# Layer 0 of a pairwise-product tower on eight cores: 780 pairs in seven chunks of 117 rows, against six chunks of 128 rows and one of twelve

## The chip, the cores and the metric

The kernel runs on one Trainium2 chip, on 8 of its cores, each with 128 of the 1024 samples. The metric is the device time of the slowest core in microseconds (us), from one launch; lower is better.

## The reference, cut to what matters

For each sample, 39 fields of 16 numbers are looked up in tables. Two layers follow: each takes products of pairs of fields, weighs them, and applies a ReLU. Then the sums over the 16 numbers go through a small MLP (208 to 512 to 256 to 1).

```python
z0 = jnp.einsum('bid,bjd->bdij', x0, x0).reshape(B, D, F0 * F0)      # 39 * 39 pairs
cur0 = jax.nn.relu(jnp.einsum('bdk,kl->bld', z0, W0))                # L = 128
next_h, direct0 = jnp.split(cur0, 2, axis=1)                         # 64 and 64
z1 = jnp.einsum('bid,bjd->bdij', x0, next_h).reshape(B, D, F0 * Fk)  # 39 * 64 pairs
cur1 = jax.nn.relu(jnp.einsum('bdk,kl->bld', z1, W1))
result = jnp.concatenate([direct0, cur1], axis=1)
return jnp.sum(result, axis=-1)
```

z0 is symmetric, so only 39 * 40 / 2 = 780 pairs are needed in layer 0, with the two weights of a pair added up.

## The kernel before, in words

A core has 2048 columns (128 samples times 16 numbers). They are worked in five batches b: two of 256 columns, three of 512. A pair of fields is one partition row of a tile; 128 such rows and 128 weight columns make one matmul that adds to `acc`, the sums of a batch. So layer 0 is 7 chunks per batch (`C0`), layer 1 is 20.

The chunks are handled in groups g of up to four tiles; the table `GROUPS` gives each g its (layer, batch, part), 35 groups in all. Layer 0 of a batch is part 0 (four tiles) and part 1 (three). For each group:

- `replicate(g)` on TensorE (PE): bf16 matmuls with 0/1 selections spread the field values to the rows of `rep` in PSUM. For part 0 of layer 0 it starts with `copy(b)`, whose result ScalarE (ACT) keeps as `x_copies`, the other factor.
- `product(g)` on VectorE (DVE), L367: `rep` times `x_copies` (layer 0) or `hidden` (layer 1) into slot g % 3 of `z`. Batches of 512 columns take two instructions (tiles 0 and 1, then the rest), the others one.
- `weigh(g)` on PE, L534: one float32 matmul per tile, which runs as two passes, each with its own weight load (two instructions in the profile).
- In layer 1 from g = 20 on, part of the tiles are split: ACT rounds `z` to float32r (`z_high`, L287), GpSimd (POOL) or DVE subtracts (`z_low`, L270, or the folded form, L381), and PE does three float32r matmuls (L550 to L552; two for a folded tile, L546 and L547) in place of the float32 one.

The weights of layer 0 arrive as two tensors `w0_a` and `w0_b` of 117 rows (`K0`), which DVE adds once (L402). `w1_high` and `w1_low` are made in the same way at g = 5 to 9 (ACT L282, DVE L354).

The order on PE is written by hand: `weigh(0)`, `weigh(1)`, ..., and ahead of tile j of group g stands `replicate(REP_AT[(g, j)])` where the table has such a key. `replicate(n)` waits for all of `product(n - 1)`, since there is one `rep`; it releases `product(n)`. On DVE the order is `product(g)`, the split work of g - 1, and then what tables hang on g: splitting gathered rows (`SPLIT_AFTER`), `sum_direct` (`DIRECT_AFTER`, L386), `sum_cur` (`CUR_AFTER`). On ACT it is `keep_copies`, `high(g)`, and `keep` of a finished batch (`KEEP_AT`). On POOL all 40 gathers (L253) come first, those of the last three quarters each after a count of products (`GATHER_AFTER`), and behind them the subtractions of L270.

The last tile of layer 1 (`FOLDED`) has 64 rows, so that its matmul has 64 weight rows; `replicate` of layer 1 works with four tiles of 32 rows.

Of the kernel before, what the change touches and what calls it, by code (L numbers as in the profile page):

```python
# [42 lines left out]
SHIFTS = FIELDS // 2 + 1  # L43
PER0 = P // FIELDS
C0 = -(-SHIFTS // PER0)
K0 = PER0 * FIELDS
# [71 lines left out]
REP_AT = {(2, 0): 2, (2, 1): 3, (3, 1): 4, (11, 0): 12, (12, 1): 13, (12, 3): 14, (13, 2): 15, (14, 2): 16, (15, 3): 17, (17, 0): 18, (18, 0): 19, (18, 3): 20, (19, 2): 21, (24, 3): 26, (25, 2): 27, (22, 3): 24, (23, 3): 25, (20, 2): 22, (21, 2): 23}  # L118
# [26 lines left out]
def program(nc, dense_t, ids, offsets, table, w0_a, w0_b, w1, sel_half, sel1_half, sel0, sel1,  # L145
            wt1, bt1, wt2, bt2, wt3, y):
    with ExitStack() as ctx:
# [9 lines left out]
        w0_sb, w0_t = sb("w0_sb", [K0, C0, L], F32), sb("w0_t", [K0, C0, L], F32)  # L157
# [19 lines left out]
        x_copies = sb("x_copies", [K0, COLS], F32)  # L177
# [24 lines left out]
        high_done, low_v_done, low_p_done = sem("high_done"), sem("low_v_done"), sem("low_p_done")  # L202
        hid_done, direct_done, cur1_done = sem("hid_done"), sem("direct_done"), sem("cur1_done")
# [18 lines left out]
        def copies(b):  # L222
            return acc[0:K0, BANK_COPY[b], 0:WIDTH[b]]

# [25 lines left out]
        @block.gpsimd  # L250
        def _(pool):
            def gather(q, turn):
                pool.indirect_dma_start(  # L253
                    out=gathered[:, q, turn, :], out_offset=None, in_=table,
                    in_offset=bass.IndirectOffsetOnAxis(ap=rows_at[:, q, turn:turn + 1], axis=0))\
                    .then_inc(rows_in[q + 1 if q else turn // HALF_TURNS], 16)

            pool.wait_ge(rows_known, 1)
            for q in range(QUARTERS):
                for turn in range(PER_LANE):  # L260
                    if q:
                        pool.wait_ge(prod_done, GATHER_AFTER[q][turn])
                    gather(q, turn)
            for g in range(N):
                for a, e, kind in split_of(g):
                    if kind == "p":


                        pool.wait_ge(high_done, units_to(g, "vpf", a))
                        pool.tensor_tensor(z_low[:, g % NZ, a:e, :], z[:, g % NZ, a:e, :],  # L270
                                           z_high[:, g % NZ, a:e, :].bitcast(F32), ALU.subtract)\
                            .then_inc(low_p_done, 1)

        @block.scalar
        def _(act):
# [24 lines left out]
            for g in range(N):  # L300
# [3 lines left out]
                if g == HIGH_W1_AT:  # L304
                    for p in range(PAIRS):
# [22 lines left out]
        def _(dve):  # L328
# [28 lines left out]
            def product(g):  # L357
                layer, b, part = GROUPS[g]
                rows, width = (P if layer else K0), WIDTH[b]
# [5 lines left out]
                other = (hidden if layer else x_copies)[0:rows, cols(b)]  # L365
                for a, e in pieces(g):
                    nc.vector.tensor_tensor(z[0:rows, g % NZ, a:e, 0:width], rep[0:rows, a:e, 0:width],  # L367
                                            over_tiles(other, e - a), ALU.mult).then_inc(prod_done, 1)

            def low(g):  # L370
                for a, e, kind in split_of(g):
                    if kind == "v":
                        dve.wait_ge(high_done, units_to(g, "vpf", a))
# [3 lines left out]
                    if kind == "f":  # L377

                        dve.wait_ge(high_done, units_to(g, "vpf", a))
                        folded = z_high[HID:P, g % NZ, a, :]  # L380
                        nc.vector.tensor_tensor(folded, z[HID:P, g % NZ, a, :], folded.bitcast(F32), ALU.subtract)\  # L381
                            .then_inc(low_v_done, 1)

# [49 lines left out]
        def _(pe):  # L433
# [7 lines left out]
            def copy(b):  # L441
# [7 lines left out]
                if b < HALVES:  # L449
                    from_half(copies(b).rearrange("p (d b) -> p d b", d=D), b, C0, K0).then_inc(copies_made, 1)  # L450
                    return
                pe.wait_ge(sel_in, 32)
                nc.tensor.matmul(copies(b), sel0_sb[:, C0, 0:K0], x_parts[:, b - HALVES, :],
# [56 lines left out]
            def weigh(g):  # L510
# [9 lines left out]
                if layer and b == 0:  # L520
                    pe.wait_ge(w1_in[part], 16)
                if split and g == FIRST_SPLIT:
                    pe.wait_ge(w1_low_done, PAIRS)
                passes = []
                for j in whole:
# [3 lines left out]
                    if layer == 0:  # L529
                        k, w = K0, w0_sb[:, GROUP * part + j, :]  # L530
# [5 lines left out]
                for a, e, kind in split:  # L536
                    if kind == "p":
                        pe.wait_ge(low_p_done, units_to(g, "p", a))
                    else:
# [15 lines left out]
            FIRST_SPLIT = next(g for g in range(N) if split_of(g))  # L555
# [35 lines left out]

def layout():
    shifts = list(range(1, SHIFTS - 1)) + [0, SHIFTS - 1]
    pair_a, pair_b = np.full((K0, C0), FIELDS * FIELDS), np.full((K0, C0), FIELDS * FIELDS)
# [3 lines left out]
    for at, s in enumerate(shifts):  # L598
        c, r = divmod(at, PER0)
        for j in range(FIELDS):  # L600
            i = (j + s) % FIELDS
            pair_a[r * FIELDS + j, c] = i * FIELDS + j
            if s:
                pair_b[r * FIELDS + j, c] = j * FIELDS + i
            sel0[rows_of_field[i], c, r * FIELDS + j] = 1
    for r in range(PER0):
        for j in range(FIELDS):
            sel0[rows_of_field[j], C0, r * FIELDS + j] = 1
# [63 lines left out]
```

## Time and profile before

| | before |
|---|---|
| median of 3 runs | 144.68 us (144.66 to 144.82) |
| the profiled execution's own time | 144.48 us |
| span of its slowest core (core 2) | 142.7 us; the eight cores 141.4 to 142.7 |
| PE busy | 123.7 us, 87% |
| DVE busy | 90.6 us, 64% |
| POOL busy | 67.8 us, 48% |
| ACT busy | 31.6 us, 22% |

The time of the profiled execution holds 1.8 us more than the span from first to last instruction. Busy time says which engine has most to do; where an engine waits, and for whom, is read from the chain of waits and from the order of instructions in time. All rows are of core 2.

### The profile page before, as it was taken

The page shows a single profiled execution, that of the slowest core. Times are in us where ns is not written, and L with a number is a line of the kernel's source. Part 1 is how long each engine was busy: PE and PEld are TensorE (multiplying, and loading weights), DVE is VectorE, ACT ScalarE, POOL GpSimd, SP SyncE. Part 2 cuts the span into 40 slices and gives each one's busy share as a digit, 9 for nine tenths or more (in the row PEclk, how much of TensorE's full clock was granted, in tenths as well). Part 3 has the DMA queues.
Part 4 walks back from the last instruction along what each step waited for, and adds up shares of the span by engine and source line. Part 5 has one row for each costly group of instructions (what it writes and reads, how often), then busy time and mean ns, then how long its engine had stood idle before and what let it go on. Part 6 is the DMA issues. An engine that isn't in the chain of part 4 may idle for free.

```text
span 142.7 us, 1338 instructions; the slowest of 8 cores (141.4 to 142.7 us)
## 1 busy us (share of the span) xinstructions
PE 123.7 (87%) x501; PEld 68.0 (48%) x501; DVE 90.6 (64%) x106; ACT 31.6 (22%) x52; POOL 67.8 (48%) x57
## 2 busy tenths in 40 slices
PE   0081679699999999999999899799999999999984
PEld 0020458366675753464443355355434544556572
DVE  0006354357998489398768689839798688965040
ACT  3000100820301100310101470260027324223031
POOL 0578732156546457253546973462037656665000
PEclk9999555999999999999999999999999999999999
DMA  4792936700000000000000000000000000000000
GB/s 25 206 271 34 247 70 150 223 12 5 5 9 3 6 5 7 9 2 2 5 5 5 5 0 0 0 5 0 0 0 0 0 0 0 0 0 0 5 2 0
DMA packets 3996, 4.71 MB, mean 33 GB/s; under 512 B 1611, under 2 KB 2524, under 8 KB 3990
## 3 DMA queue, kind: packets, MB, share of 16 engines
q1 hardware_dynamic: 2710, 4.30, 11.6%
q0 software_dynamic: 1280, 0.33, 3.0%
q8 instruction: 4, 0.07, 0.2%
q14 instruction: 2, 0.02, 0.0%
HBM read 4.63 MB, written 0.00 MB: 32 GB/s over the span
## 4 chain that ended last, share of the span: by engine, by line
PE 74%; DVE 8%; POOL 6%; issue 5%; DMA 4%; ACT 1%; SPq 0%; DVEq 0%; POOLq 0%
PE acc L534 46%; DVE z L367 5%; POOL gathered L253 4%; PE acc L550 4%; PE acc L552 4%; PE acc L551 4%; PE rep L437 3%; PE rep L476 3%; PE rep L491 3%; DMA offsets_sb<-offsets 2%; DMA gathered<-table,rows_at 2%; PE rep L460 2%; POOL z_low L270 2%; PE acc L582 1%; PE acc L547 1%
## 5 line engine op out<-in xcount | busy, mean ns | idle before, releaser
L534 PE MATMUL acc<-z,w_sb 128*128 128x256 f32 (+4 forms) x218 | 82.8, 512 | 1.3 <-DVE z L367 1.3
L253 POOL DMA_INDIRECT gathered<-table,rows_at x40 | 39.9, 997 | 39.1 <-DVE z L367 27.1
L367 DVE TENSOR_TENSOR z<-rep,hidden 128x1024 f32<-128x1024 f32 x40 | 47.5, 1217 | 13.2 <-PE rep L491 8.0
L534 PEld LDWEIGHTS acc<-z,w_sb 128*128 128x128 f32 (+2 forms) x218 | 40.4, 197 | 24.5 <-issue 16.7
L270 POOL TENSOR_TENSOR z_low<-z,z_high 128x1024 fp32r<-128x1024 f32 (+1 forms) x13 | 27.7, 2134 | 24.1 <-ACT z_high L287 24.0
L367 DVE TENSOR_TENSOR z<-rep,x_copies 117x1024 f32<-117x1024 f32 (+2 forms) x16 | 16.9, 1087 | 16.7 <-PE rep L437 6.6
L287 ACT ACTIVATE z_high<-z 128x1024 fp32r<-128x1024 f32 (+1 forms) x16 | 14.0, 894 | 42.8 <-DVE z L367 42.8
L550 PE MATMUL acc<-z_high,w_high 128*128 128x512 f32 x23 | 13.8, 602 | 0.0
L559 PE MATMUL rep<-sel_half_sb 128*128 128x512 bf16 x8 | 3.4, 598 | 7.7 <-DMA sel_half_sb<-sel_half 7.7
L278 ACT ACTIVATE x_copies<-acc 117x512 f32<-117x512 f32 (+1 forms) x5 | 2.6, 511 | 30.6 <-PE acc L437 23.2
L552 PE MATMUL acc<-z_low,w_high 128*128 128x512 f32 x23 | 9.1, 394 | 0.0
L551 PE MATMUL acc<-z_high,w_low 128*128 128x512 f32 x23 | 9.0, 392 | 0.0
L491 PE MATMUL rep<-x_parts,sel_sb 32*128 32x512 bf16 x60 | 5.9, 384 | 1.5 <-DVE z_high L381 0.9
L491 PEld LDWEIGHTS rep<-x_parts,sel_sb 32*128 32x128 bf16 x60 | 1.5, 90 | 11.8 <-DVE z L367 7.4
L437 PE MATMUL rep<-x_half,sel_half_sb 128*128 128x256 bf16 x28 | 5.2, 346 | 1.3 <-issue 1.3
L550 PEld LDWEIGHTS acc<-z_high,w_high 128*128 128x128 f32 x23 | 4.3, 189 | 3.9 <-issue 2.8
L296 ACT ACTIVATE hidden<-acc 64x512 f32<-64x512 f32 (+1 forms) x5 | 2.5, 496 | 15.8 <-PE acc L534 15.8
L551 PEld LDWEIGHTS acc<-z_high,w_low 128*128 128x128 f32 x23 | 4.3, 189 | 2.8 <-issue 2.4
L476 PE MATMUL rep<-x_parts,sel_sb 128*128 128x512 bf16 x21 | 5.5, 380 | 0.0
L559 PEld LDWEIGHTS rep<-sel_half_sb 128*128 128x128 bf16 x8 | 1.0, 138 | 9.4 <-DMA sel_half_sb<-sel_half 7.7
L402 DVE TENSOR_TENSOR w_sb<-w_sb,w_t 117x896 f32<-117x896 f32 x1 | 1.1, 1091 | 6.6 <-DMA w_t<-w_b 6.6
L552 PEld LDWEIGHTS acc<-z_low,w_high 128*128 128x128 f32 x23 | 4.3, 188 | 1.0
(48 smaller groups left out, 66.1 us busy)
## 6 DMA issues: line engine op xcount, KB each, us to landing
w_sb<-w SPq DMA_DIRECT2D x5, 256.0 KB
gathered<-table,rows_at POOLq DMA_INDIRECT x40
sel_half_sb<-sel_half SPq DMA_DIRECT2D x1, 512.0 KB, 6.0
wt_sb<-wt SPq DMA_DIRECT2D x1, 512.0 KB
w_sb<-w_a SPq DMA_DIRECT2D x1, 409.5 KB
w_t<-w_b SPq DMA_DIRECT2D x1, 409.5 KB
sel_sb<-sel SPq DMA_DIRECT2D x1, 256.0 KB
wt_cur<-wt SPq DMA_DIRECT2D x1, 256.0 KB
```

The source lines that it names most:

```text
L253: pool.indirect_dma_start(out=gathered[:, q, turn, :], out_offset=None, in_=table, in_offset=bass.IndirectOffsetOnAxis(ap=rows_at[:, q, tu ...
L270: pool.tensor_tensor(z_low[:, g % NZ, a:e, :], z[:, g % NZ, a:e, :], z_high[:, g % NZ, a:e, :].bitcast(F32), ALU.subtract)\
L287: nc.scalar.activation(z_high[:, g % NZ, a:e, :], z[:, g % NZ, a:e, :], ACT.Copy)\
L367: nc.vector.tensor_tensor(z[0:rows, g % NZ, a:e, 0:width], rep[0:rows, a:e, 0:width], over_tiles(other, e - a), ALU.mult).then_inc(prod_do ...
L437: last = nc.tensor.matmul(out, sel_half_sb[:, place, sel, 0:rows], half_of(x_half[:, half, :], place), start=(place == 0), stop=(place == ...
L476: last = nc.tensor.matmul(rep[:, j, :], sel0_sb[:, c, :], x_parts[:, b - HALVES, :], start=True, stop=True)
L491: last = nc.tensor.matmul(rep[:, j, :], sel1_sb[rows, part, :], x_parts[rows, b - HALVES, :], start=True, stop=True)
L534: last = nc.tensor.matmul(out, w, z[0:k, slot, j, 0:width], start=(part == 0 and j == whole[0]), stop=(final and not split and j == whole[ ...
L550: nc.tensor.matmul(out, w1_high[:, part, j, :], z_high[:, slot, j, :], start=False, stop=False)
L551: nc.tensor.matmul(out, w1_low[:, part, j, :], z_high[:, slot, j, :], start=False, stop=False)
L552: last = nc.tensor.matmul(out, w1_high[:, part, j, :], z_low[:, slot, j, :], start=False, stop=end)
L559: nc.tensor.matmul(rep[:, GROUP - 1, :], sel_half_sb[:, 0, 0, :], sel_half_sb[:, 0, 0:QCOLS // P, :].rearrange("k c m -> k (c m)"), start= ...
```

## The change

Layer 0 gets another layout of its 780 pairs: chunks 1 to 6 hold 128 pairs each (768), chunk 0 holds the other 12, in rows 0 to 11. A matching (`hosts()`) gives each pair to one of its two fields, so that row r always hosts field r % 39. `x_copies`, `w0_sb`, `w0_t` and the products now have 128 rows. The count of chunks (7), of groups and of selection matmuls stays.

Chunk 0 is weighed in another way. In batches 0 and 1 (256 columns) its float32 matmul takes 32 rows of weights and of `z`. In batches 2 to 4 (512 columns) it is a new kind "o" of split: ACT writes the rounded chunk to rows 0 to 31 and again to rows 64 to 95 of `z_high`, DVE writes the remainder to rows 32 to 63 (`low_over`, ahead of everything else that follows `product(g)`), and PE does one float32r matmul of 96 rows against `w0_over`, which has the rounded weights twice and their remainder. This matmul comes last in its group (g = 12, 18, 25) and not first. `w0_over` is made at g = 5, by two instructions of ACT and one of DVE.

```diff
-SHIFTS = FIELDS // 2 + 1
 PER0 = P // FIELDS
-C0 = -(-SHIFTS // PER0)
-K0 = PER0 * FIELDS
+FULL0 = FIELDS * (FIELDS + 1) // 2 // P
+C0 = FULL0 + 1
+OVER = FIELDS * (FIELDS + 1) // 2 - FULL0 * P
...
     layer, b, part = GROUPS[g]
+    if layer == 0 and b >= 2 and part == 0:
+        return [(0, 1, "o")]
     if layer == 0 or b < 2:
         return []
...
-        w0_sb, w0_t = sb("w0_sb", [K0, C0, L], F32), sb("w0_t", [K0, C0, L], F32)
+        w0_sb, w0_t = sb("w0_sb", [P, C0, L], F32), sb("w0_t", [P, C0, L], F32)
+        w0_over = sb("w0_over", [PARTS * BLOCK, L], F32R)
...
             def high(g):
                 for a, e, kind in split_of(g):
                     act.wait_ge(prod_done, products_to(g, e - 1))
+                    if kind == "o":
+
+                        over = z[0:BLOCK, g % NZ, a, :]
+                        nc.scalar.activation(z_high[0:BLOCK, g % NZ, a, :], over, ACT.Copy).then_inc(high_done, 1)
+                        nc.scalar.activation(z_high[2 * BLOCK:3 * BLOCK, g % NZ, a, :], over, ACT.Copy)\
+                            .then_inc(over_done, 1)
+                        continue
...
                 if g == HIGH_W1_AT:
+                    act.wait_ge(w0_summed, 1)
+                    for row in (0, BLOCK):
+                        nc.scalar.activation(w0_over[row:row + BLOCK, :], w0_sb[0:BLOCK, 0, :], ACT.Copy)\
+                            .then_inc(w0_high_done, 1)
                     for p in range(PAIRS):
                         w1_high_piece(p)
...
+            def low_over(g):
+                for a, e, kind in split_of(g):
+                    if kind == "o":
+                        dve.wait_ge(high_done, units_to(g, "vpfo", a))
+                        nc.vector.tensor_tensor(z_high[BLOCK:2 * BLOCK, g % NZ, a, :], z[0:BLOCK, g % NZ, a, :],
+                                                z_high[0:BLOCK, g % NZ, a, :].bitcast(F32), ALU.subtract)\
+                            .then_inc(low_o_done, 1)
...
             for g in range(N):
                 product(g)
+                low_over(g)
                 if g:
                     low(g - 1)
                 if g in SPLIT_AFTER:
                     split(SPLIT_AFTER[g])
+                if g == HIGH_W1_AT:
+                    dve.wait_ge(w0_high_done, 1)
+                    nc.vector.tensor_tensor(w0_over[2 * BLOCK:3 * BLOCK, :], w0_sb[0:BLOCK, 0, :],
+                                            w0_over[0:BLOCK, :].bitcast(F32), ALU.subtract).then_inc(w0_over_done, 1)
...
                     if layer == 0:
-                        k, w = K0, w0_sb[:, GROUP * part + j, :]
+                        k = P if GROUP * part + j else BLOCK
+                        w = w0_sb[0:k, GROUP * part + j, :]
...
+                        if kind == "o":
+                            pe.wait_ge(over_done, units_to(g, "o"))
+                            pe.wait_ge(low_o_done, units_to(g, "o"))
+                            last = nc.tensor.matmul(out, w0_over[:, :], z_high[0:PARTS * BLOCK, slot, j, :],
+                                                    start=False, stop=end)
+                            continue
```

In `REP_AT` five keys change, (12, 1) and (12, 3) to (12, 2) and (12, 0), (18, 0) and (18, 3) to (18, 1) and (18, 0), (25, 2) to (25, 3), which leaves each replication behind the same count of matmuls of its group.

PE around `weigh(12)` before (L476 with three matmuls is `replicate(13)`, the L460 rows are `replicate(14)` and `replicate(15)`):

```order
L534 MATMUL acc<-z,w_sb 128x512
L476 MATMUL rep<-x_parts,sel_sb 128x512 x3
L534 MATMUL acc<-z,w_sb 128x512 x2
L460 MATMUL rep<-x_half,sel_half_sb 128x256 x4
L534 MATMUL acc<-z,w_sb 128x512 x3
L460 MATMUL rep<-x_half,sel_half_sb 128x256 x4
L534 MATMUL acc<-z,w_sb 128x512
```

And with the change (L508 and L492 are the same replications, L570 is the float32 matmul):

```order
L570 MATMUL acc<-z,w_sb 128x512
L508 MATMUL rep<-x_parts,sel_sb 128x512 x3
L570 MATMUL acc<-z,w_sb 128x512 x2
L492 MATMUL rep<-x_half,sel_half_sb 128x256 x4
L584 MATMUL acc<-z_high,w_over 128x512
L570 MATMUL acc<-z,w_sb 128x512 x2
L492 MATMUL rep<-x_half,sel_half_sb 128x256 x4
L570 MATMUL acc<-z,w_sb 128x512
```

Ahead of `replicate(14)` nothing is removed; behind it one of three float32 matmuls has become the one of L584.

DVE at the same place before, from `product(12)` to `product(13)`, with `sum_direct(0)` between them:

```order
L367 TENSOR_TENSOR z<-rep,hidden 128x4x256
L367 TENSOR_TENSOR z<-rep,x_copies 117x1024 x2
L386 TENSOR_REDUCE top_dir<-direct 64x16
L367 TENSOR_TENSOR z<-rep,x_copies 117x1024
L367 TENSOR_TENSOR z<-rep,x_copies 117x512
```

And with the change:

```order
L386 TENSOR_TENSOR z<-rep,hidden 128x4x256
L386 TENSOR_TENSOR z<-rep,x_copies 128x1024 x2
L407 TENSOR_TENSOR z_high<-z,z_high 32x512
L413 TENSOR_REDUCE top_dir<-direct 64x16
L386 TENSOR_TENSOR z<-rep,x_copies 128x1024
L386 TENSOR_TENSOR z<-rep,x_copies 128x512
```

The subtraction stands between `product(12)` and `product(13)`, ahead of the sum.

## Rows read from the trace of the kernel before

**Rows 1.** The page: busy us and share of the engines; chain of waits by engine.
```profile
PE 123.7 (87%) x501; PEld 68.0 (48%) x501; DVE 90.6 (64%) x106; ACT 31.6 (22%) x52; POOL 67.8 (48%) x57
...
PE 74%; DVE 8%; POOL 6%; issue 5%; DMA 4%; ACT 1%; SPq 0%; DVEq 0%; POOLq 0%
```

**Rows 2.** Chain that ended last: start us, us, what; matmul spacing around 83 us.
```profile
82.73 0.23 PE acc L551
...
83.89 1.72 PE acc L534 x4
```

**Rows 3.** Groups by form: busy us, mean ns; prices of small instructions.
```profile
L287 ACT ACTIVATE z_high<-z 128x512 fp32r<-128x512 f32 x6 | 3.4, 621 | 3.6 <-DVE z L367 3.6
L354 DVE TENSOR_TENSOR w_low<-w_sb,w_high 128x512 fp32r<-128x512 f32 x5 | 3.4, 681 | 0.0
L381 DVE TENSOR_TENSOR z_high<-z,z_high 64x512 fp32r<-64x512 f32 x3 | 2.7, 908 | 1.3 <-ACT z_high L287 1.2
```

**Rows 4.** Timeline at groups 12 to 15: start us, us, engine, line, operation.
```profile
49.71 2.36 DVE L367 TENSOR_TENSOR z<-rep,x_copies 117x1024 f32<-117x1024 f32 x2 [1.90 <-PE rep L476]
...
51.98 0.56 DVE L386 TENSOR_REDUCE top_dir<-direct 64x16 f32<-64x256 f32 x1
...
52.98 1.82 DVE L367 TENSOR_TENSOR z<-rep,x_copies 117x1024 f32<-117x1024 f32 x2 [0.44 <-PE rep L476]
...
54.86 0.29 PE L460 MATMUL rep<-x_half,sel_half_sb 32*128 32x256 bf16 x4 [0.20 <-DVE z L367]
```

**Rows 5.** Chain that ended last, from group 13 to group 20.
```profile
55.15 2.77 PE acc L534 x6
...
75.69 1.24 DVE z L367
...
77.19 0.94 POOL gathered L253
...
79.48 2.37 POOL z_low L270
...
81.90 0.39 PE rep L491 x4
```

**Rows 6.** Timeline of DVE at group 19.
```profile
72.77 1.82 DVE L367 TENSOR_TENSOR z<-rep,x_copies 117x1024 f32<-117x1024 f32 x2 [1.24 <-issue]
```

**Rows 7.** Timeline at groups 25 to 28.
```profile
102.37 2.36 DVE L367 TENSOR_TENSOR z<-rep,hidden 128x1024 f32<-128x1024 f32 x2 [0.94 <-PE rep L491]
...
104.64 1.04 DVE L386 TENSOR_REDUCE top_cur<-cur 128x32 f32<-128x512 f32 x1
...
105.02 0.40 PE L491 MATMUL rep<-x_parts,sel_sb 32*128 32x512 bf16 x4
...
105.59 2.35 DVE L367 TENSOR_TENSOR z<-rep,hidden 128x1024 f32<-128x1024 f32 x2
...
108.12 0.39 PE L491 MATMUL rep<-x_parts,sel_sb 32*128 32x512 bf16 x4
```

**Rows 8.** Timeline of PE at groups 7 to 10; those with 43.09 hold a 64-row matmul.
```profile
40.94 1.99 PE L534 MATMUL acc<-z,w_sb 128*128 128x256 f32 x8
42.87 0.29 PE L460 MATMUL rep<-x_half,sel_half_sb 32*128 32x256 bf16 x4
43.09 2.38 PE L534 MATMUL acc<-z,w_sb 128*128 128x256 f32 x8
45.40 0.40 PE L460 MATMUL rep<-x_half,sel_half_sb 32*128 32x256 bf16 x8
```

**Rows 9.** Timeline at the start: groups 0 to 2, and DVE before them.
```profile
11.32 1.09 DVE L402 TENSOR_TENSOR w_sb<-w_sb,w_t 117x896 f32<-117x896 f32 x1 [6.58 <-DMA w_t<-w_b]
...
12.98 0.27 DVE L342 CAST parts<-gathered 128x80 bf16<-128x80 f32 x1 [0.57 <-DMA gathered<-table,rows_at]
...
27.73 0.70 PE L534 MATMUL acc<-z,w_sb 117*128 117x256 f32 x2 [1.32 <-DVE z L367]
```

**Rows 10.** Stretches of core 2; columns: busy by engine, PEclk (granted clock), DMA share, GB/s.
```profile
20.10:25.60 5.50, 5.50 (x20) 4.40 (x19) 2.62 (x6) 0.03 (x1) 0.96 (x1) 0.61 0.64 132
```

More of the change, by code:

```diff
@@ L222, in copies @@
         def copies(b):
-            return acc[0:K0, BANK_COPY[b], 0:WIDTH[b]]
+            return acc[:, BANK_COPY[b], 0:WIDTH[b]]
         @block.sync
@@ L358, in product @@
                 layer, b, part = GROUPS[g]
-                rows, width = (P if layer else K0), WIDTH[b]
+                width = WIDTH[b]
                 dve.wait_ge(rep_done, g + 1)
@@ L364, in product @@
                     dve.wait_ge(main_done, g - NZ + 1)
-                other = (hidden if layer else x_copies)[0:rows, cols(b)]
+                other = (hidden if layer else x_copies)[:, cols(b)]
                 for a, e in pieces(g):
-                    nc.vector.tensor_tensor(z[0:rows, g % NZ, a:e, 0:width], rep[0:rows, a:e, 0:width],
+                    nc.vector.tensor_tensor(z[:, g % NZ, a:e, 0:width], rep[:, a:e, 0:width],
                                             over_tiles(other, e - a), ALU.mult).then_inc(prod_done, 1)
@@ L521, in weigh @@
                     pe.wait_ge(w1_in[part], 16)
+                if split and g == FIRST_OVER:
+                    pe.wait_ge(w0_high_done, 2)
+                    pe.wait_ge(w0_over_done, 1)
                 if split and g == FIRST_SPLIT:
@@ L553, in weigh @@
                 last.then_inc(main_done, 1)
-            FIRST_SPLIT = next(g for g in range(N) if split_of(g))
+            FIRST_OVER = next(g for g in range(N) if split_of(g))
+            FIRST_SPLIT = next(g for g in range(N) if split_of(g) and GROUPS[g][0])
             pe.wait_ge(sel_half_in, 16)
@@ L589, in _, with hosts, place @@
             last.then_inc(mlp_mm, 1)
+def hosts():
+    room = [FULL0 * (PER0 + (f < P - PER0 * FIELDS)) + (f < OVER) for f in range(FIELDS)]
+    held = [[] for _ in range(FIELDS)]
+    def place(pair, asked):
+        for f in pair:
+            if f in asked:
+                continue
+            asked.add(f)
+            if len(held[f]) < room[f]:
+                held[f].append(pair)
+                return True
+            for other in held[f]:
+                if place(other, asked):
+                    held[f].remove(other)
+                    held[f].append(pair)
+                    return True
+        return False
+    for s in range(FIELDS // 2 + 1):
+        for f in range(FIELDS):
+            assert place((f, (f + s) % FIELDS), set())
+    return held
 def layout():
-    shifts = list(range(1, SHIFTS - 1)) + [0, SHIFTS - 1]
-    pair_a, pair_b = np.full((K0, C0), FIELDS * FIELDS), np.full((K0, C0), FIELDS * FIELDS)
+    pair_a, pair_b = np.full((P, C0), FIELDS * FIELDS), np.full((P, C0), FIELDS * FIELDS)
     rows_of_field = [[f // PER_LANE * BLOCK + i * PER_LANE + f % PER_LANE for i in range(PARTS)] for f in range(FIELDS)]
@@ L597, in layout @@
     sel_half, sel1_half = np.zeros((P, HALVES, C0 + 1, P)), np.zeros((P, PAIRS + 1, P))
[L598 to L608, printed above, removed]
+    for f, pairs in enumerate(hosts()):
+        rows = range(f, P, FIELDS)
+        sel0[rows_of_field[f], C0, f::FIELDS] = 1
+        places = [(r, c + 1) for c in range(FULL0) for r in rows] + [(f, 0)]
+        for (r, c), (i, j) in zip(places, pairs):
+            other = j if i == f else i
+            pair_a[r, c] = f * FIELDS + other
+            if other != f:
+                pair_b[r, c] = other * FIELDS + f
+            sel0[rows_of_field[other], c, r] = 1
     for lane in range(LANES):
```

18 lines of the change are left out of this document (10 added, 8 removed).

## Prediction

> **What bounds the kernel now.** First the busy times and the chain of waits by engine [rows 1]: PE is busy for 87% of the span and holds 74% of the chain that ended last, so time taken from PE counts, unless another engine holds PE just behind the place. DVE and POOL hold 8% and 6%; where they do is what decides here, because the change touches PE at a handful of places. So next come the chain in order of time [rows 2, 5], for what a matmul costs and for the waits between g = 12 and g = 20, then the timeline around the groups that the change edits: g = 12 [rows 4], g = 25 [rows 7], and the start, g = 0 to 2 [rows 9, 10]. The last view is a place where a matmul of fewer than 128 rows stands among full ones [rows 8].
>
> **The gross gain.** Four passes of float32 matmul take 1.72 us, so one 512-column matmul is 2 x 0.43 = 0.86 us; one float32r pass adds 0.23 us [rows 2]. Each "o" matmul so saves 0.86 - 0.23 = 0.63 us of PE, and there are three: 1.89 us. All three are the last matmul of their group, behind a replication. What of it arrives is read place by place.
>
> **g = 12.** PE starts `replicate(14)` at 54.86, after 0.20 us of waiting for DVE's `product(13)`; DVE itself waited 0.44 us for `replicate(13)` before that product [rows 4]. The new subtraction goes into this gap. Its price is that of a 128 x 512 subtraction with both inputs in SBUF, 0.68 us [rows 3]; consecutive DVE instructions overlap by some 0.09 us (104.64 + 1.04 against 105.59) [rows 7], so 0.59 are added. The sum that began at 51.98 begins at 52.57 and ends at 53.13; `product(13)` can start 0.09 before that end, at 53.04 to 53.06, against 52.98 [rows 4]. So `replicate(14)` is 0.08 late. ACT's first copy of the chunk is released by the first half of `product(12)` (49.71 + 1.2 = 50.9) and takes 0.62 [rows 3, 4], so it is done before 51.98 and nobody waits for it; the second (to about 52.2) and the subtraction are done long before PE comes to the "o" matmul behind 54.86. From 55.15 on PE runs six instructions in 2.77 us to `replicate(15)` [rows 5], and here 0.63 go. Sum at this place: -0.63 + 0.08 = -0.55. What follows (ACT's `hidden`, `product(16)`) is released by that PE work and moves with it.
>
> **g = 18.** The "o" matmul stands behind `replicate(20)`. But the chain leaves PE there: `replicate(20)` releases `product(20)` at 75.69; its first half releases a gather on POOL at 77.19, a second gather follows, then `z_low` at 79.48 for 2.37 us, and PE starts `replicate(22)` at 81.90 only when that is done [rows 5]. None of this contains the matmul that is shortened. PE waits longer there instead; this place gives 0. On DVE the subtraction (0.59) lies in the 1.24 us of slack before `product(19)` [rows 6].
>
> **g = 25.** Behind `replicate(27)` PE would reach `replicate(28)` at 105.02 - 0.63 = 104.39, but it needs `product(27)`, which ends at 102.37 + 2.36 = 104.73. DVE then makes `sum_cur` (104.64) and `product(28)` at 105.59, with no idle time, so `product(28)` does not move, and ends at 105.59 + 2.35 = 107.94. `replicate(29)`, at 108.12 now, can start at 108.00 [rows 7]. This place gives -0.12. The subtraction (0.59) delays `product(26)` by 0.2, which the 0.94 us that DVE waits before `product(27)` take up.
>
> **g = 0 and 2.** Here chunk 0 stays float32 and gets 32 rows; the columns are what they were. [Rows 8] price a switch of row count: eight float32 passes of 256 columns take 42.87 - 40.94 = 1.93 us among 128-row ones, and 45.40 - 43.09 = 2.31 us where two of them have 64 rows, 0.38 more. At g = 0 the 32-row matmul stands between 128-row ones just so, and PE is busy without a gap from 20.10 to 25.60 [rows 10], so +0.38. The granted clock there is 0.61 on the mean, half speed (1.2 GHz) for much of it; the switch may cost double, and then the work pushed past the rise of the clock runs at full speed (2.4 GHz), which gives about half back. I keep 0.38. At g = 2 PE has waited for DVE before chunk 0 and replicates with 32-row tiles right behind it [rows 9], so there is one switch less: -0.1, from the 0.22 us between starts that each 32-row replication takes (43.09 - 42.87) [rows 8].
>
> The page "TensorEngine Tiling (Array Packing)" of the Trainium skill, Key Properties, speaks against this edit: a change of tiling mode drains the engine. The page "TensorE: Matmul & The Clock Gate" of the same skill, in its table of what matters for a kernel, says that a single matmul with K = 32 takes the time of K = 128. By the first the +0.38 stands, as the 64-row rows have it; by the second alone the sum would lose this term.
>
> **The loads.** Two weight tensors grow from 117 to 128 rows, 9%. DVE waits 6.58 us for them, adds them at 11.32, and then waits another 0.57 us for gathered rows [rows 9]. 9% of the 6.58 are 0.6, which this slack covers, so 0 is taken; 9% of all of 11.32 us is 1.0, so the upper end is +0.45, and the lower is 0, as the gathers stay. The "w0_over" instructions at g = 5 (two of ACT, one of DVE, each under 0.68) lie in idle time. Products of 128 in place of 117 rows cost the same, as time goes by columns.
>
> **Sum.** -0.55 + 0 - 0.12 + 0.38 - 0.1 = -0.39 us, against this execution's 144.48: 144.09. The median of the runs shown is 0.20 higher, 144.68; so 144.29, or 0.27% faster. About 0.2%, 0.29 us, is what a measurement of this kernel can tell from no change; the forecast is barely beyond it.
>
> **Rivals.**
> 1. *A matmul of few rows costs nothing extra.* For it: same columns, same passes. Against: the 0.38 of [rows 8]. The time: -0.55 - 0.12 = -0.67, 144.0.
> 2. *The gain at g = 12 turns into a DVE wait.* The three 64-row subtractions take 2.7 us together, against 0.68 each for a larger one, so at least one was stretched, to as much as 2.7 - 2 x 0.68 = 1.34 [rows 3]; if the new one takes that, or starts late because ACT does, `replicate(14)` is 0.7 late and the 0.63 are used up. Against: POOL runs gathers at that time, no subtraction. Or the 96-row matmul is a switch as well (0.2 to 0.38). Sum near 0: 144.7.
> 3. *Slower: the switch to 32 rows dominates.* Price 0.76 at half clock at g = 0 if nothing comes back, and another 0.38 or more at g = 2: with two such places the cost passes the 0.67 gained and needs 0.96 to be seen as slower. At 0.76 + 0.6 = 1.36 the sum is +0.7: 145.4. For it: g = 0 does run at half clock [rows 10]. Against: at g = 2 PE has just been idle.
> 4. *All three gains arrive* (POOL and DVE are not what holds PE at 81.90 and 105 to 108): -1.89 + 0.08 + 0.28 = -1.53, 143.2. Against: the waits stand in the chain [rows 5].
>
> **Chances.** The sum as worked 0.57 (its own range 144.0 to 144.6, with some 0.35 of it beyond the 0.2%), rival 1 0.11, rival 2 0.14, rival 3 0.13, rival 4 0.05. So faster 0.35 + 0.11 + 0.05 = 0.51; within 0.2% 0.22 + 0.14 = 0.36; slower 0.13. The range takes in rival 1 and 2 and the loads' upper end, and leaves out rival 4 and most of rival 3: 143.8 to 145.0.
>
> **What would show it.** At g = 12, `product(13)` about 0.1 us later relative to `product(12)`, and `replicate(15)` some 2.15 us behind the end of `replicate(14)`, against 2.77. At g = 18 and 20, a PE wait that is 0.6 us longer ahead of `replicate(22)`, with POOL's `z_low` as releaser. At g = 25, `replicate(29)` following `replicate(28)` in 3.2 us, more than the 3.10 of now. At g = 0, 14 float32 passes that take longer than now, with a gap behind the second. The forecast is wrong if the 32-row matmul shows no gap, if DVE's subtraction takes over 1 us, or if PE no longer waits for POOL at `replicate(22)`.

## The result, and the profile after it

The changed kernel takes 147.20 us (median of 4 executions, 146.09 to 147.47), the kernel before 144.67 us (4 executions on the same chip, 143.88 to 144.82): 1.0172 times as long, 95% interval [1.0117, 1.0226]. The forecast, 144.3 us with 143.8 to 145.0, missed in size and in sign.

In experiments 3, 4 and 5 one execution each took about 164 us, with the granted clock of one die's four cores at 0.81 to 0.90; the medians include these, the ratios leave them out.

The profiled execution of the changed kernel is its shortest, 146.09 us. From the list of its cores (span, mean granted TensorE clock):

```profile
core 3: 144.3 us, clock 1.000
core 4: 141.9 us, clock 0.964
```

Before, the eight cores lay between 141.4 and 142.7 us, mean 142.05. Here the mean is 142.94, and core 3 stands out. In the other four executions that were recorded the slowest core has 145.2 to 145.7 us at a mean clock of 0.941, and the mean over the cores is 143.67. In the kernel before no core has a clock below 0.964 in any of its executions beside these runs. The difference of the medians divides accordingly: the mean over the cores rises by 143.67 - 142.05 = 1.62, and the slowest core stands 1.78 above it in place of 0.65, another 1.13; less the 0.20 by which the median of before lies over its profiled execution, this is 2.55 us, against 2.53 measured. The 0.65 is one execution. In the 54 executions of the kernel before that were run beside the experiments the slowest core stands 0.99 above the mean, so rather 0.8 than 1.13 of the spread belong to the change.

The page of the changed kernel (busy times, the chain by engine), which answers to [rows 1]:

```profile
PE 123.3 (85%) x498; PEld 67.2 (47%) x498; DVE 93.1 (65%) x110; ACT 35.9 (25%) x60; POOL 67.6 (47%) x57
...
PE 61%; DVE 16%; issue 10%; DMA 5%; POOL 4%; ACT 2%; SPq 1%; DVEq 0%; POOLq 0%
```

PE is busy for 0.4 us less and holds only 61% of the chain, against 74%. What is gone from PE has become waits.

To find the place, each core was cut at starts of ACT instructions that every kernel has: the copies of x that it keeps for each of the five batches (at g = 0, 2, 12, 18 and 25), `hidden` of batch 2, the last `cur`, and the output. Means over the eight cores, us; the last column is experiment 1, the change without its 32-row matmuls:

```
stretch                          before  changed  128 rows
to the copies at g=0              15.46   15.41   14.97
to those at g=2 (g=0, 1)           9.41   10.50    8.94
to those at g=12                  23.31   23.30   23.41
to hidden of batch 2              10.39   10.07   10.07
to the copies at g=18              8.60    8.60    8.59
to those at g=25                  27.43   27.41   27.42
to the last cur                   40.15   40.06   40.05
to the output (last MLP)           5.48    5.78    5.78
to the end                         1.82    1.81    1.80
span                             142.05  142.94  141.04
```

The g = 12 and g = 25 gains are there (-0.32, -0.09), g = 18 gives nothing (-0.02), and two places cost: the start, +1.09 on the mean, and the last MLP, +0.30.

**The start.** The chain of the changed kernel shows the 14 float32 passes of g = 0 and 1 as one piece (start us, us, what), here on core 3:

```profile
20.01 6.18 PE acc L570 x14
```

Over the eight cores this piece takes 5.30 to 6.36 us (mean 5.79); before it took 3.77 to 5.17 (4.70). The reason is in the clock. Stretches of 1 us of PE on core 6 of the changed kernel (window, length, busy with count, granted clock, DMA share, GB/s):

```profile
23.00:24.00 1.00, 1.00 (x4) 0.50 0.44 14
24.00:25.00 1.00, 1.00 (x4) 0.50 0.60 28
25.00:26.00 1.00, 1.00 (x7) 0.94 0.51 152
```

0.50 is the lower of PE's two levels, 1.2 GHz; it reaches 2.4 GHz only after 25. On core 2 of the kernel before, the latest there, it does so in the microsecond before:

```profile
23.00:24.00 1.00, 1.00 (x4) 0.50 0.38 23
24.00:25.00 1.00, 1.00 (x5) 0.82 0.81 137
25.00:26.00 1.00, 1.00 (x10) 1.00 0.95 207
```

The same view of core 0 of the kernel that has the new layout but 128 rows throughout (experiment 2):

```profile
19.00:20.00 1.00, 1.00 (x5) 0.50 0.14 17
20.00:21.00 1.00, 1.00 (x5) 0.65 0.00 0
21.00:22.00 1.00, 1.00 (x6) 1.00 0.93 231
```

A second sign of the clock is how long a float32 weight load takes. Groups by form, weight loads (line, engine, operation, names, shapes, count | busy us, mean ns | idle), first core 6 of the changed kernel between 24 and 25 us, then core 0 of the other between 21 and 22:

```profile
L570 PEld LDWEIGHTS acc<-z,w_sb 128*128 128x128 f32 x3 | 1.0, 338 | 0.3
```

```profile
L568 PEld LDWEIGHTS acc<-z,w_sb 128*128 128x128 f32 x5 | 1.0, 190 | 0.1
```

338 ns at 1.2 GHz, 190 ns at 2.4 GHz. This sign is the safer one: in the changed kernel the records of cores 3, 5 and 7 show a granted clock of 1.00 for the whole span, yet their loads take 337 ns in these microseconds. By the loads the clock rises between 21.3 and 24.3 us before, and between 23.6 and later than 25 after.

**g = 12.** Timeline of core 3 (start us, us, engine, line, operation, [idle before it <- releaser]), which answers to [rows 4]:

```profile
51.39 2.36 DVE L386 TENSOR_TENSOR z<-rep,x_copies 128x1024 f32<-128x1024 f32 x2 [1.90 <-PE rep L508]
...
53.77 0.68 DVE L407 TENSOR_TENSOR z_high<-z,z_high 32x512 fp32r<-32x512 f32 x1
...
54.49 0.58 DVE L413 TENSOR_REDUCE top_dir<-direct 64x16 f32<-64x256 f32 x1
...
54.99 1.80 DVE L386 TENSOR_TENSOR z<-rep,x_copies 128x1024 f32<-128x1024 f32 x2
...
56.85 0.29 PE L492 MATMUL rep<-x_half,sel_half_sb 32*128 32x256 bf16 x4 [0.51 <-issue]
57.07 0.50 PE L584 MATMUL acc<-z_high,w_over 96*128 96x512 f32 x1
...
59.22 0.29 PE L492 MATMUL rep<-x_half,sel_half_sb 32*128 32x256 bf16 x4
```

`product(13)` begins 3.60 us after `product(12)`, against 52.98 - 49.71 = 3.27 before: 0.33 late, and PE waits 0.51 in place of 0.20. PE goes from `replicate(14)` to `replicate(15)` in 2.37 us; before it was 0.62 more. Gain 0.62, given back 0.31.

**g = 18 to 22.** Timeline of PE, first core 2 of the kernel before (`replicate(22)`), then core 3 of the changed kernel, which answers to the last of [rows 5]:

```profile
81.90 0.39 PE L491 MATMUL rep<-x_parts,sel_sb 32*128 32x512 bf16 x4 [0.39 <-POOL z_low L270]
```

```profile
79.47 0.40 PE L523 MATMUL rep<-x_parts,sel_sb 32*128 32x512 bf16 x4 [0.32 <-DVE z L386]
...
83.24 0.40 PE L523 MATMUL rep<-x_parts,sel_sb 32*128 32x512 bf16 x4 [0.60 <-POOL z_low L278]
```

The last is `replicate(22)`: POOL's `z_low` still releases it. The one ahead of it, `replicate(21)`, waits as well, for `product(20)`.

**g = 25.** Timeline of core 3, which answers to [rows 7]:

```profile
103.71 2.36 DVE L386 TENSOR_TENSOR z<-rep,hidden 128x1024 f32<-128x1024 f32 x2 [0.56 <-PE rep L523]
...
105.98 1.04 DVE L413 TENSOR_REDUCE top_cur<-cur 128x32 f32<-128x512 f32 x1
...
106.12 0.40 PE L523 MATMUL rep<-x_parts,sel_sb 32*128 32x512 bf16 x4 [0.32 <-DVE z L386]
...
109.34 0.39 PE L523 MATMUL rep<-x_parts,sel_sb 32*128 32x512 bf16 x4
```

`replicate(28)` waits for `product(27)`, and `replicate(29)` comes 3.22 us behind it, against 3.10.

### The profile page after: what moved, and what is told of

Same layout as the page of the kernel before. It is cut to its first block, busy times and chain, and to the rows that moved or that the text cites. A ratio compares the mean times of both kernels' runs of the same rounds, so it can differ in the third digit from the quotient of the medians.

```text
span 144.3 us, 1348 instructions; the slowest of 8 cores (141.9 to 144.3 us)
## 1 busy us (share of the span) xinstructions
PE 123.3 (85%) x498; PEld 67.2 (47%) x498; DVE 93.1 (65%) x110; ACT 35.9 (25%) x60; POOL 67.6 (47%) x57
## 4 chain that ended last, share of the span: by engine, by line
PE 61%; DVE 16%; issue 10%; DMA 5%; POOL 4%; ACT 2%; SPq 1%; DVEq 0%; POOLq 0%
PE acc L570 35%; DVE z L386 10%; DMA w_t<-w_b 5%; PE acc L592 4%; PE acc L594 4%; PE acc L593 4%; PE rep L469 3%; PE rep L523 3%; POOL gathered L261 3%; PE rep L492 2%; PE rep L508 2%; POOL z_low L278 2%; PE acc L625 1%; DVE top_cur L413 1%; PE acc L589 1%
## 5 line engine op out<-in xcount | busy, mean ns | idle before, releaser
L570 PE MATMUL acc<-z,w_sb 128*128 128x256 f32 (+2 forms) x212 | 81.0, 513 | 1.3 <-DVE z L386 1.3
L570 PEld LDWEIGHTS acc<-z,w_sb 128*128 128x128 f32 (+1 forms) x212 | 39.5, 198 | 23.7 <-issue 16.0
L386 DVE TENSOR_TENSOR z<-rep,x_copies 128x1024 f32<-128x1024 f32 (+2 forms) x16 | 16.9, 1084 | 16.0 <-PE rep L469 6.0
L286 ACT ACTIVATE x_copies<-acc 128x512 f32<-128x512 f32 (+1 forms) x5 | 2.6, 511 | 31.5 <-issue 13.5
L508 PE MATMUL rep<-x_parts,sel_sb 128*128 128x512 bf16 x21 | 5.5, 380 | 0.0
L492 PE MATMUL rep<-x_half,sel_half_sb 32*128 32x256 bf16 x48 | 3.4, 276 | 2.0 <-DVE z L386 1.5
L469 PE MATMUL acc<-x_half,sel_half_sb 128*128 128x256 bf16 x4 | 1.0, 341 | 4.6 <-DVE x_half L369 4.6
```

Of the source, the lines that this page charges most:

```text
L386: nc.vector.tensor_tensor(z[:, g % NZ, a:e, 0:width], rep[:, a:e, 0:width], over_tiles(other, e - a), ALU.mult).then_inc(prod_done, 1)
L469: last = nc.tensor.matmul(out, sel_half_sb[:, place, sel, 0:rows], half_of(x_half[:, half, :], place), start=(place == 0), stop=(place == ...
L492: return nc.tensor.matmul(rep[:, j, 0:WIDTH[b]].rearrange("p (d b) -> p d b", d=D), sel1_half_sb[rows, sel, :], half_of(x_half[rows, b, :] ...
L508: last = nc.tensor.matmul(rep[:, j, :], sel0_sb[:, c, :], x_parts[:, b - HALVES, :], start=True, stop=True)
L570: last = nc.tensor.matmul(out, w, z[0:k, slot, j, 0:width], start=(part == 0 and j == whole[0]), stop=(final and not split and j == whole[ ...
```

## The experiments

Two theories of the loss at the start stood against each other first. A: the 32-row matmul of the first chunk costs it. B: the wider loads, the data or the new work (splits, ACT, DVE) do.

**1. All matmuls of chunk 0 with 128 rows, the rest of the change kept.**

```diff
-                        k = P if GROUP * part + j else BLOCK
+                        k = P
```

> The changed kernel, but chunk 0 is weighed with all 128 rows in batches 0 and 1 (k = P); the added rows are zero, the result is the same. Theory A (the 32-row matmul at the start is the loss: switches of row count while the clock is low, and a later rise of the clock): the stretch from the first x_copies to the second falls from a mean of 10.5 us over the cores (9.4 before) back to about 9.4, no core comes out at a granted clock of 0.94, and the time is about 144.6 to 145.0, as what remains is -0.3 at g = 12, -0.1 at g = 25 and +0.3 in the tail. Theory B (the loss is in the new layout or the loads, not in the row count): the stretch stays at 10.5 and the time near 147.

Measured 144.67 us (143.67 to 146.23), ratio to before 0.9993 [0.9963, 1.0024]. The 14 passes take 3.67 to 4.96 us, mean 4.25. The 2.5 us are gone with this one line; zeros in the added rows cost nothing.

**2. The new layout alone: no "o" matmuls, the order of before, 128 rows.**

```diff
-    if layer == 0 and b >= 2 and part == 0:
-        return [(0, 1, "o")]
...
-REP_AT = {... (12, 2): 13, (12, 0): 14, ... (18, 1): 19, (18, 0): 20, ... (25, 3): 27, ...}
+REP_AT = {... (12, 1): 13, (12, 3): 14, ... (18, 0): 19, (18, 3): 20, ... (25, 2): 27, ...}
```

> The new layout alone: six chunks of 128 and one of 12 rows, each weighed as a full float32 matmul, no kind o in groups 12, 18 and 25. Theory A: the same as before in every stretch, 144.7. Theory B: near 147. Theory on the tail (ACT's first mlp1 comes 0.3 us later in the changed kernel because its program is 8 instructions longer): from the last cur to y 5.48 us here, as before, and 5.78 in the run with all of kind o.

Measured 144.57 us (144.29 to 145.02), 0.9983 [0.9959, 1.0008]. The mean time up to the first copies is 14.86 us against 15.46: the wider loads cost nothing.

**3. The layout and the 32 rows at g = 0 and 2, nothing else.**

```diff
-                        k = P
+                        k = P if GROUP * part + j or b >= HALVES else BLOCK
```

> The new layout with 32 rows for chunk 0 in batches 0 and 1 only, no kind o; g = 12, 18 and 25 as before. Theory A: first x_copies to second 10.5 us, some cores at a granted clock of 0.94, time 146.5 to 147.5. Theory B: as the layout alone. If kind o was the loss: 144.7.

Measured 147.63 us (4 executions, 147.51 the shortest), without an interval, beside 144.90 for before. So the two 32-row matmuls alone bring all of it back. From the copies at g = 0 to those at g = 2 it takes 11.07 us. Its 14 passes take 5.39 to 6.57 us, and seven of eight cores reach 2.4 GHz only after 25 us. The chain of core 1 has

```profile
19.48 6.57 PE acc L568 x14
```

The traces hold a second cost. Stretches of core 1 of this kernel (window, length, busy with counts of PE, PEld, DVE, ACT, POOL, granted clock, DMA share, GB/s):

```profile
27.00:28.00 1.00, 0.30 (x3) 0.02 (x1) 0.66 (x1) 0.96 (x4) 0.00 (x0) 1.00 0.45 152
28.00:29.00 1.00, 0.38 (x5) 0.35 (x6) 0.56 (x1) 0.95 (x4) 0.17 (x1) 1.00 0.02 8
29.00:30.00 1.00, 1.00 (x8) 0.66 (x4) 0.52 (x1) 1.00 (x3) 0.78 (x1) 0.83 0.00 0
30.00:31.00 1.00, 1.00 (x4) 0.73 (x4) 0.71 (x1) 1.00 (x3) 0.02 (x1) 0.50 0.13 8
...
33.00:34.00 1.00, 1.00 (x8) 0.62 (x6) 0.28 (x1) 0.00 (x0) 0.14 (x1) 0.96 0.10 7
```

PE is busy for 0.30 and 0.38 of two microseconds, where it waits for DVE before g = 2, and at 30 us the clock is back at 1.2 GHz for over three. This happens on cores 1, 3 and 4: they take 24.65 us from g = 2 to 11, the others 23.4 on the mean. The mean clock of cores 1 and 3 over the span is then 0.941, the value that the slowest core of the changed kernel has in every execution but the profiled one.

**4. The kernel before, with 32 rows in its very first float32 matmul.** It leaves out rows 32 to 116 of the first chunk of batch 0.

```diff
-                        k, w = K0, w0_sb[:, GROUP * part + j, :]
+                        k = K0 if g or j else BLOCK
+                        w = w0_sb[0:k, GROUP * part + j, :]
```

> The kernel before, with only the first float32 matmul of g = 0 cut to 32 rows (rows 32 to 116 of that chunk are left out of the sums of batch 0). Theory A: first x_copies to second rises from 9.4 to 10.3 us or more and the time to 146 or more from this one edit. Theory B: 144.7.

Measured 147.07 us against 144.90, 1.0141 [1.0084, 1.0198]. One matmul cut to 32 rows makes the old kernel about 2 us slower, with none of the new layout in it. From the copies at g = 0 to those at g = 2 it takes 10.89 us, against 9.41. The second cost of experiment 3 is not there. The clock rises as late, but does not fall again, though PE waits as long for DVE before g = 2. Stretches of PE on core 5 (window, length, busy with count, granted clock, DMA share, GB/s):

```profile
27.00:28.00 1.00, 1.00 (x7) 0.60 0.65 266
28.00:29.00 1.00, 0.66 (x6) 1.00 0.00 0
29.00:30.00 1.00, 0.03 (x1) 1.00 0.00 0
30.00:31.00 1.00, 1.00 (x7) 1.00 0.00 0
```

Every core takes 23.25 to 23.62 us from g = 2 to 11. Here g = 2 has all its rows, in experiment 3 it has 32.

**5. The layout, and 64 rows in the first float32 matmul.**

```diff
-                        k = P
+                        k = P if g or j else HID
```

> The new layout, no kind o, chunk 0 of batch 0 with 64 rows (128 rows everywhere else). Theory A1 (what costs is the switch away from 128 rows, whatever the count): first x_copies to second 10.4 us or more, time 146 or more, as with 32 rows. Theory A2 (what costs is how little of the array the matmul occupies): in between, 9.5 to 10.2 us, time 145 to 146. Against both: 9.1 us, 144.6.

Measured 145.94 us against 144.68, 1.0096 [1.0059, 1.0133]; 14 passes in 5.12 to 6.57 us, mean 6.01, and 10.69 us between the copies. 64 rows delay the rise as well, which is nearer to theory A1 than to A2, though the time stays just under the 146 that A1 asked for.

**11. 32 rows in the first matmul of g = 2 alone** (on top of kernel 6 below).

```diff
-                        k = P
+                        k = BLOCK if g == 2 and j == 0 else P
```

> 128 rows for chunk 0 at g = 0 and 32 rows at g = 2 alone, sum_direct(0) at g = 11, 8 warm-up matmuls. By the traces so far g = 2 gains 0.1 us where the clock stays up (second to third x_copies 23.15 in place of 23.25), so 144.2. Theory F (few rows at g = 2, right after a wait of 1.3 us, make the clock fall again in some cores near 30 us): some cores have 24.6 in that stretch, a granted clock of 0.94, and the time is 0.5 us or more above 144.3.

Measured 144.68 us against 144.95, 0.9971 [0.9946, 0.9997]. From g = 2 to 11 its undisturbed cores take 23.14 us, kernel 6's 23.25: the -0.1 of the prediction. Where the clock has risen early, the place g = 2 costs nothing. Where it has risen late this is open. In the profiled executions only cores 1 and 3 of experiment 3, with a late rise and a fall, have a mean clock of 0.941. Such a core (0.941 or 0.942) is found in four of five executions of the changed kernel, in the three of experiment 3 at 147.5 to 147.7 us and in one of four of kernel 9; all three kernels have 32 rows at g = 0 and at g = 2. There is none in those of experiments 4 and 5 (seven executions besides the two of 164 us), which have few rows at g = 0 alone, and none where g = 0 has all its rows. So the few rows at g = 2 seem to matter behind a late rise; no run has them with a late rise of another origin.

**9 and 10. Twice the warm-up matmuls**, in the changed kernel and in kernel 6, to have the clock up before g = 0.

```diff
-WARM_UP = 8
+WARM_UP = 16
```

> The changed kernel as it is, with 16 in place of 8 warm-up matmuls ahead of the first copy, in time in which PE waits for gathered rows. Theory C (the 32-row matmul costs mostly because it stands where TensorE runs at half clock and holds the clock there longer): where the clock is full before g = 0, the 32-row matmul costs 0.4 us at most, first x_copies to second falls from 10.5 to 7.5 or less, and the time is under 144.5. Theory S (the switches of row count themselves cost over 1 us): the stretch stays 1 us above what the partner run below has. If the added matmuls do not bring the clock up or it falls again: first x_copies to second stays at 10 to 11 and the time near 147.

> 128 rows for chunk 0 in batches 0 and 1, sum_direct(0) at g = 11, and 16 warm-up matmuls: the partner without the 32-row matmuls. Theory C: first x_copies to second about 0.4 us below the run before, 7.1, time 142 to 143, which beats both kernels. If the clock does not come up: 144.3, as with 8.

Kernel 9: 148.59 us (147.88 to 148.90), 1.0266 [1.0234, 1.0298]. Kernel 10: 145.54 us (143.11 to 146.07, 4 executions), without an interval; its shortest lies below all 13 executions of before beside it (144.22 to 145.84), so whether the added matmuls help there is open. Both forecasts, under 144.5 and 142 to 143, missed. But the two kernels price the switch with the clock already up. Timeline of PE, core 1 of kernel 9 and core 0 of kernel 10:

```profile
17.33 0.83 PE L469 MATMUL rep<-x_half,sel_half_sb 128*128 128x256 bf16 x6 [1.32 <-DVE z L386]
18.09 3.48 PE L570 MATMUL acc<-z,w_sb 32*128 32x256 f32 x14
```

```profile
17.64 0.83 PE L469 MATMUL rep<-x_half,sel_half_sb 128*128 128x256 bf16 x6 [1.32 <-DVE z L386]
18.30 3.19 PE L570 MATMUL acc<-z,w_sb 128*128 128x256 f32 x14
```

The block takes 3.48 - 3.19 = 0.29 us more, and it begins 0.76 in place of 0.66 behind the start of the replications ahead of it. From that start to the end of the block it is 4.24 against 3.85: at 2.4 GHz the 32-row matmul costs 0.39 us. At 1.2 GHz only an estimate can be had: the starts of two passes of 128 rows lie 0.427 apart, 14 of them make 5.98, and the longest block of experiments 3 to 5 is 6.57, 0.59 more. So the switch itself costs what [rows 8] said, and half as much again at half clock, not double; the rest of the loss is the late rise.

Why kernel 9 is slower nevertheless is seen on core 7, slowest in each of its executions:

```profile
19.64 1.46 PE L469 MATMUL rep<-x_half,sel_half_sb 128*128 128x256 bf16 x6 [3.31 <-issue]
```

PE stands for 3.31 us before these, as `product(0)` comes late there, and g = 0 and 1 then take 12.64 us, on the other cores from 7.06. On cores 2 and 6 the clock is up for g = 0 and 1 and falls at 25 us, and they take 25.77 and 26.00 us from g = 2 to 11; core 4 of kernel 10, with 128 rows, falls there too (24.66). A fall needs neither a late rise nor few rows. Some cores end at 138.4 us and one at 146.6; the kernel's time is the last.

**6. The sum moved.** `sum_direct(0)` goes from behind `product(12)` to behind `product(11)` (on top of kernel 1), to test what holds the rest of the gain at g = 12.

```diff
-DIRECT_AFTER = {12: 0, 13: 1, 19: 2, 25: 3, 31: 4}
+DIRECT_AFTER = {11: 0, 13: 1, 19: 2, 25: 3, 31: 4}
```

> The changed kernel with 128 rows for chunk 0 in batches 0 and 1, and sum_direct(0) moved from g = 12 to g = 11, so that only the new subtraction stands between product(12) and product(13) on DVE. If the 0.3 us that g = 12 fell short of 0.63 were DVE's subtraction plus sum: third x_copies to the hidden of batch 2 falls from 10.07 us to about 9.76, that is 0.63 below the 10.39 of the kernel before. If PE itself was short there (a switch of row count around the 96-row matmul): it stays near 10.07, or falls by no more than 0.1.

Timeline of core 0:

```profile
50.87 0.68 DVE L407 TENSOR_TENSOR z_high<-z,z_high 32x512 fp32r<-32x512 f32 x1
...
51.75 1.82 DVE L386 TENSOR_TENSOR z<-rep,x_copies 128x1024 f32<-128x1024 f32 x2 [0.20 <-PE rep L508]
...
53.63 0.29 PE L492 MATMUL rep<-x_half,sel_half_sb 32*128 32x256 bf16 x4 [0.20 <-DVE z L386]
```

DVE is idle again before `product(13)`, PE waits the 0.20 of before, and the stretch takes 9.76 us: all of 0.63 gained. Measured 144.33 us (143.71 to 145.06) against 144.68, 0.9957 [0.9936, 0.9979]: it and kernel 11, which is built on it, are the only ones here whose interval lies below that of no change.

**7 and 8. POOL's wait at replicate(22) taken away**, with "o" (on kernel 1) and without (on kernel 2): group 20 loses its split into float32r passes, so no `z_low(20)` is made on POOL.

```diff
-    if g < 20:
+    if g < 21:
```

> The changed kernel with 128 rows for chunk 0 in batches 0 and 1, and the splitting of layer 1 begins at g = 21 in place of 20, so that PE does not wait for POOL's z_low(20). Theory P (the gain of g = 18 is lost in that wait): the stretch from the hidden of batch 2 to the last x_copies, 36.02 us in every run so far, falls by some 0.6 us more than in the run without kind o that has the same edit. Rival: the gain is lost elsewhere, and both runs change alike.

> The partner of the run before: the layout alone, without kind o, splitting of layer 1 from g = 21. The float32 form costs PE 0.34 us more for the two tiles of g = 20, and the wait of 0.4 us ahead of replicate(22) goes: the stretch from hidden to the last x_copies stays within 0.2 of 36.02.

Kernel 7: 144.49 us, 0.9990 [0.9975, 1.0005]; kernel 8: 145.07, 1.0022 [1.0000, 1.0044]. From `hidden` of batch 2 to the copies at g = 25 they take 8.60 + 27.14 = 35.74 and 8.60 + 27.37 = 35.97 us: 0.23 of the 0.63 arrive when POOL is out of the way. PE on core 0 of kernel 7 shows where the next 0.3 are:

```profile
74.08 1.88 PE L570 MATMUL acc<-z,w_sb 128*128 128x512 f32 x4
...
76.28 0.39 PE L523 MATMUL rep<-x_parts,sel_sb 32*128 32x512 bf16 x4 [0.32 <-DVE z L386]
```

`replicate(21)` waits 0.32 for `product(20)`. The remainder, under 0.1, was not traced.

**12. A longer program on ACT.** Six spare copies in idle time at g = 5, on kernel 2. The theory: the last MLP is later because ACT has 60 instructions in place of 52.

```diff
+                    for i in range(6):
+                        nc.scalar.activation(spare[:, i, :], w0_sb[0:BLOCK, 0, :], ACT.Copy)
```

> The layout alone, no kind o, with six spare instructions on ACT at g = 5 (a 32 x 128 copy into a buffer that nobody reads), so that ACT has 60 as in the changed kernel. Theory L (the 0.3 us of the tail come with the length of ACT's program): from the last cur to y 5.78 us, as in the changed kernel. Rival (they come with kind o, its semaphores or buffers): 5.48.

One execution, 145.81 us. The last MLP takes 5.78 us, kernel 2's 5.48. Timelines at the end, first the kernel before (core 2), then the changed kernel (core 3), then kernel 12 (core 2):

```profile
136.97 1.16 PE L576 MATMUL rep<-top_cur,wt_cur 128*128 128x128 f32 x8 [0.50 <-DVE top_cur L421]
...
137.56 0.75 ACT L319 ACTIVATE mlp<-rep,bt_sb 128x128 f32<-128x128 f32 x2 [1.49 <-PE rep L576]
```

```profile
138.21 1.16 PE L619 MATMUL rep<-top_cur,wt_cur 128*128 128x128 f32 x8 [0.50 <-DVE top_cur L453]
...
139.11 0.63 ACT L338 ACTIVATE mlp<-rep,bt_sb 128x128 f32<-128x128 f32 x2 [1.79 <-PE rep L619]
```

```profile
136.02 1.16 PE L620 MATMUL rep<-top_cur,wt_cur 128*128 128x128 f32 x8 [0.50 <-DVE top_cur L454]
...
136.92 0.62 ACT L339 ACTIVATE mlp<-rep,bt_sb 128x128 f32<-128x128 f32 x2 [1.79 <-PE rep L620]
```

ACT's first activation starts 0.90 behind the start of those matmuls, 0.59 before, and its idle time reads 1.79 in place of 1.49. All seven kernels with 60 instructions on ACT (the change, 1, 6, 9 to 12) have 5.78; the seven with 52 to 59 have 5.48, kernel 7 with 59 among them; every single core has 5.47 or 5.48, or 5.78 or 5.79. The queue that brings instructions moves 3 packets in each of the seven, 2 or 1 in the others:

```profile
q14 instruction: 3, 0.02, 0.1%
```

That ACT waits for a further piece of its program is what these suggest; it is argued, not shown. Kernels 7 and 8 lose 0.37 us between the start of the output copy and the end (2.18, not 1.81), which stays unexplained.

## Why the prediction failed, step by step

- **g = 0, predicted +0.38; measured +1.09 on the mean of the profiled execution, and with what follows from it most of the 2.5 us of the median. This is the step that failed.** The price of the switch was right at 2.4 GHz (0.39 for 0.38) and too high at 1.2 GHz (about 0.59 for 0.76). Wrong was the sentence that followed it, that "the work pushed past the rise of the clock runs at full speed", with the rise itself taken as fixed. The rise comes later, by 1 to 3 us, because of the 32-row matmul (experiments 3 and 4), and every microsecond by which it is later is PE work at half speed. The sum was made on a stretch with a mean clock of 0.61 [rows 10], and the value most in need of a bound, when that clock rises, had none: a block that stays at 1.2 GHz throughout was to be had from the rows as 14 passes at double price.
- **Second in the same step: the time is that of the slowest of eight cores.** Each core rises at its own moment (21.3 to 24.3 us before), some fall back at 30 us after a late rise (experiment 3), and the slowest of them counts. The prediction worked with one core's trace. Of the 2.5 us, 0.8 to 1.1 are distance between the slowest core and the mean.
- **Rival 3 (slower, chance 0.13) had the right sign and half of the right mechanism.** The switch at g = 0 does decide. But it was asked to cost something at g = 2 as well, and to cost by its own price; g = 2 alone costs nothing (experiment 11), and what it adds behind a late rise came by way of the clock, not by its price. 147.2 is out of reach of its 145.4.
- **Two pages.** By the 0.39 us between kernels 9 and 10, PE loses time round a 32-row matmul; the rule of the Trainium skill, "TensorEngine Tiling (Array Packing)", Key Properties, that a change of mode drains the engine, agrees. The rule of the Trainium skill, "TensorE: Matmul & The Clock Gate", in its table of what matters, that a single matmul with K = 32 takes the time of K = 128, does not agree with what such a matmul costs among 128-row ones, and the measurement decides: at 2.4 GHz it came 0.39 us dearer, and at the start one of them cost 2 us of the kernel.
- **g = 12, predicted -0.55; measured -0.32.** PE's side was right (-0.62). The 0.08 given back were 0.31. The text let the subtraction overlap with its neighbours by 0.09 and priced it at 0.59. It starts only when `product(12)` is done (0.11 more), the sum starts 0.72 behind it (0.13 more), and `product(13)` 0.50 behind that in place of 0.47. Experiment 6 shows that the sum behind the subtraction was what held it.
- **g = 18, predicted 0; measured -0.02.** POOL's `z_low` releases `replicate(22)`, as said, but after a wait of 0.60 in place of 0.39, and not 0.6 longer. The rest went into a second hold that the prediction did not name: 0.32 us on `product(20)` at `replicate(21)`.
- **g = 25, predicted -0.12; measured -0.09 to -0.12**, with `replicate(29)` 3.22 behind `replicate(28)`, as said.
- **g = 2, predicted -0.1; measured -0.1** by itself (experiment 11). In the changed kernel five cores take 23.14 or 23.15 us there, but core 3 takes 24.07, and the mean is as before.
- **Loads, predicted 0; measured 0** or a little less (experiment 2).
- **Missing from the sum: +0.30 in the last MLP.** The w0_over and "o" instructions on ACT were put down at nothing because idle time hides each of them. It does, but they lengthen ACT's program.

Left open: by what the chip decides to raise the clock later when the first float32 matmul has 32 or 64 of 128 rows. It is not the data (the added rows of kernels 1 and 2 hold zeros as well) and not the 0.4 to 0.6 us of the switch by itself. Open as well is what makes the clock fall again at 30 us in experiment 3 and not in experiment 4. Left open too is what makes one core of the profiled execution of the change take 24.07 us from g = 2 to 11 where the others take 23.2: `replicate(6)` and `product(6)` are 1 us late there. Single cores of kernels 1 and 2 show the same, so it does not belong to the change.

## What to carry to other kernels

Where the profile shows the granted clock at half level on the critical path, work out the block at half speed throughout and look at the duration of the weight loads on every core, since an edit that moves the rise costs more than its own time. In this kernel a matmul of few rows cost 0.39 us between 128-row ones once the clock was up, and gained 0.1 where 32-row replications stand behind it; in front of the rise it was better to keep all rows, filled with zeros. And a subtraction put into an engine's gap is paid for by what stood just behind it: experiment 6 took back 0.3 us by moving one sum ahead.

## What was not expected of the hardware

- One float32 matmul of 32 rows (of 64 as well) at the start moved the rise of TensorE's clock from 21.3 to 24.3 us to 23.6 to over 25 us, and the whole kernel by 1.0 to 1.4%.
- With 32 rows at g = 0 and 2, three cores whose clock rose late had it fall again at 30 us, after two microseconds in which PE was busy for 0.30 and 0.38. With 32 rows at g = 0 alone it rose as late and stayed up, though PE was busy for 0.66 and 0.03.
- More warm-up matmuls (16 for 8) in the changed kernel brought one core to 138.4 us and one to 146.6: 2.7% slower than before.
- The granted clock in the records can read 1.00 on cores whose float32 weight loads take 337 ns, as at 1.2 GHz, and not the 190 ns of 2.4 GHz.
- Six short instructions of ACT, in idle time 100 us earlier, made the last MLP 0.30 us later.
